# QKV stage of a transformer block kernel: another order of the blocks, and the last block's split and stores moved into the attention

**Trace summary.** How to read it: one execution, slowest core, us unless ns; L and a number is a source line. 1 busy time by engine, 2 the same in 40 slices (tenths; PEclk the granted TensorE clock), 3 DMA queues, 4 the chain that set the end, 5 groups by cost and what they waited for, 6 DMA issues and landing times. The chain is left out here.

```text
span 1845.6 us, 38270 instructions
## 1 busy us (share of the span) xinstructions
PE 1729.5 (94%) x14751; PEld 726.0 (39%) x14751; DVE 1601.5 (87%) x1949; ACT 1467.4 (80%) x2734; POOL 383.9 (21%) x561
## 2 busy tenths in 40 slices
PE   4699998779999999999999999999999999899998
PEld 3488776412222222222222222222222223477886
DVE  7466775879999999999999999999999999377665
ACT  2365564619999999999999999999999998656565
POOL 4266552300000000000000000000010000175665
PEclk9799998959999999999999999999999999999999
DMA  4463330220100010001000111010101110154442
GB/s 109 71 144 121 109 111 14 98 90 4 33 25 22 21 34 24 22 21 35 23 22 22 35 32 38 22 35 25 45 24 34 34 30 21 42 137 111 133 132 77
DMA packets 66612, 100.70 MB, mean 55 GB/s; under 512 B 12358, under 2 KB 34375, under 8 KB 65917
## 3 DMA queue, kind: packets, MB, share of 16 engines
q1 hardware_dynamic: 62177, 96.10, 18.8%
q10 hardware_dynamic: 4187, 2.12, 0.5%
q0 software_dynamic: 64, 0.04, 0.0%
HBM read 86.52 MB, written 11.30 MB: 53 GB/s over the span
## 5 line engine op out<-in xcount | busy, mean ns | idle before, releaser
L1239 DVE TENSOR_REDUCE at_mx<-ps 128x1 f32<-128x1024 f32 x1024 | 1167.9, 1213 | 18.7 <-PE ps L1168 18.6
L1127 ACT ACTIVATE at_prob<-ps 128x512 f32<-128x512 f32 x2048 | 1111.7, 595 | 65.3 <-PE ps L1192 44.9
L1204 PE MATMUL ps<-at_prob,vals 128*32 128x256 f32 x8192 | 655.5, 392 | 15.0 <-ACT at_sums L1132 15.0
L1168 PE MATMUL ps<-k_head,q_head 48*128 48x512 bf16 x2048 | 640.9, 389 | 19.8 <-PEq L790 13.6
L1192 PE MATMUL ps<-q_head,k_head 51*128 51x512 bf16 x2048 | 630.8, 383 | 5.4 <-ACT at_prob L1127 0.4
L1204 PEld LDWEIGHTS ps<-at_prob,vals 128*32 128x32 f32 x8192 | 162.3, 108 | 429.1 <-ACT at_prob L1127 403.8
L687 POOL TENSOR_TENSOR e_part<-e_silu,e_cw 128x512 f32<-128x512 f32 (+1 forms) x208 | 268.4, 1291 | 211.0 <-ACT e_silu L657 99.5
L1192 PEld LDWEIGHTS ps<-q_head,k_head 51*128 51x128 bf16 x2048 | 130.0, 93 | 435.2 <-ACT at_prob L1127 405.3
L700 DVE TENSOR_TENSOR ps<-e_part,ps 128x512 f32<-128x512 f32 (+1 forms) x208 | 144.6, 695 | 144.4 <-POOL e_part L687 141.8
L1057 POOL TENSOR_TENSOR at_mparts<-at_neg,at_zero 128x8 bf16<-128x8 f32 x64 | 12.9, 202 | 1104.3 <-DVE at_neg L1247 1104.3
L657 ACT ACTIVATE e_silu<-ps 128x512 f32<-128x512 f32 (+1 forms) x208 | 124.3, 597 | 124.3 <-PE ps L613 122.4
(11 more groups left out here) (255 smaller groups left out, 1171.7 us busy)
## 6 DMA issues: line engine op xcount, KB each, us to landing
e_cw<-comb_rows SPq DMA_DIRECT2D x80, 256.0 KB, 3.4
e_cw<-comb_rows SPq DMA_DIRECT2D x32, 224.0 KB, 3.2
e_cw<-comb_rows SPq DMA_DIRECT2D x32, 192.0 KB, 3.2
q_head<-q_rows SPq DMA_DIRECT2D x64, 96.0 KB
k_head<-k_rows SPq DMA_DIRECT2D x64, 96.0 KB
e_cw<-comb_rows SPq DMA_DIRECT2D x32, 160.0 KB, 2.9
e_cw<-comb_rows SPq DMA_DIRECT2D x48, 96.0 KB, 2.6
e_cw<-comb_rows SPq DMA_DIRECT2D x32, 128.0 KB, 3.2
```

The source lines that it names most:

```text
L1127: act.activation(prob[:, t % PROBS, c, :], ps[:, S + n % SRING, :], ACT.Exp).then_inc(exped, 1)
L1168: made = pe.matmul(ps[:, M + 2 * (r % MRING) + one, :], q[h % BUFS][HALF:HALF + KR, tile * P:(tile + 1) * P], k[h % BUFS][HALF:HALF + KR, ...
L1204: done_one = pe.matmul(ps[32 * j:32 * j + 32, O, half * HALF_BLK:(half + 1) * HALF_BLK], vals[h % BUFS][:, g, :], prob[:, t % PROBS, j // ...
L1239: dve.tensor_reduce(mx[u % BUFS][:, j // 2, j % 2:j % 2 + 1], ps[:, at:at + 2, :].rearrange("p a t -> p (a t)"), AX.X, ALU.max).then_inc(m ...
```

**Starting point.**

| | us |
|---|---|
| time, median of 3 (lowest, highest) | 1843.55 (1843.53, 1846.18) |
| the profiled execution: its time, its span | 1847.48, 1845.6 |
| normalising of the eight blocks begins on VectorE (L909) | 320.90, 330.27, 341.56, 346.06, 350.51, 354.95, 359.40, 363.85 |
| last loads of heads 1 and 2 issued (L962) | 390.45 |
| first turned maxima copied, and placed (L1139, L1088) | 400.93, 401.28 |
| busy over the span: PE, DVE, ACT, POOL | 1729.5, 1601.5, 1467.4, 383.9 |
| granted clock, 320 to 330, 330 to 340, 340 to 370, 370 to 400 us | 1.00, 0.69, 0.89 to 1.00, 0.50 |

**Task.**

```python
q = _rms_norm((x @ wq.T).reshape(b, s, HEADS, HEAD_DIM), q_norm_w)
k = _rms_norm((x @ wk.T).reshape(b, s, HEADS, HEAD_DIM), k_norm_w)
v = (x @ wv.T).reshape(b, s, HEADS, HEAD_DIM)
q = _apply_rope(q, rope_cos, rope_sin)   # turns only the last 508 tokens of each batch
k = _apply_rope(k, rope_cos, rope_sin)
q = q / math.sqrt(HEAD_DIM)
scores = jnp.einsum('bqhd,bkhd->bhqk', q, k)
attn = jax.nn.softmax(scores.astype(jnp.float32), axis=-1)
out = jnp.einsum('bhqk,bkhd->bqhd', attn, v).reshape(b, s, HIDDEN)
return out @ wo.T
```

**Patch.** The blocks are worked in the order 3, 0, 1, 2, 7, 4, 5, 6. The rotated ones are then the first and the fifth, and the first batch is complete with the fourth. For the eighth block worked, the QKV stage ends with its normalising: its cast stands at the start of ScalarE's attention program, its subtraction and its cast behind the second and the third reduction of VectorE, its subtractions on GpSimd behind the copies of the values, and its two stores between the loads of head 1 and head 2. Its buffers are lent by tiles of the attention that are still free. The buffers for the remainders are now two in place of three.

```diff
@@ -150,8 +150,6 @@
                          stats=stats, beside=nxt)
         qk_loaded = [sem(f"qk_loaded{i}") for i in range(BUFS)]
         qk_stored = [sem(f"qk_stored{i}") for i in range(3)]
-        qkv_phase(nc, sem, ps, xnT, (wqT, wkT, wvT), norm_w, head_mean, swap, rope, ident, v,
-                  q_rows, k_rows, q_head, k_head, qk_loaded, qk_stored)
         with ExitStack() as sums_ctx:
             def kept(name, shape, dt=F32):
 
@@ -160,8 +158,11 @@
             sums_stored = sem("sums_stored")
             late = Late(sem, kept, ps, x, stats, xnT, ident, gateT, logits, rank, combT, comb_rows[1], woT,
                         sum_rows, inv_rows, sums_stored)
+            last = LastBlock(sem, qk_stored, late, q_rows, k_rows)
+            qkv_phase(nc, sem, ps, xnT, (wqT, wkT, wvT), norm_w, head_mean, swap, rope, ident, v,
+                      q_rows, k_rows, q_head, k_head, qk_loaded, qk_stored, last)
             attention_phase(nc, sem, kept, ps, v, identb, q_head, k_head, vals, q_rows, k_rows, qk_loaded,
-                            qk_stored, sum_rows, sums_stored, late)
+                            qk_stored, sum_rows, sums_stored, late, last)
             expert_phase(nc, sem, "e3", ps, x, xnT, wgate, wup, wdown, comb_rows[1], late.comb_stored, ident,
                          q_head + k_head[:1], out_dram=out_dram, beside=late, sums_stored=sums_stored)
 
@@ -757,8 +758,12 @@
                 sp.wait_ge(stored, 16 * NB)
 
 
+QK_ORDER = [3, 0, 1, 2, 7, 4, 5, 6]
+TURNED = [m for m, n in enumerate(QK_ORDER) if n % BPS == BPS - 1]
+
+
 def qkv_phase(nc, sem, ps, xnT, weights, norm_w, head_mean, swap, rope, ident, v, q_rows, k_rows,
-              q_head, k_head, qk_loaded, stored):
+              q_head, k_head, qk_loaded, stored, last_block):
 
 
 
@@ -775,15 +780,11 @@
     cosed = sem("qk_cosed")
     sined = sem("qk_sined")
     roped = sem("qk_roped")
-    part0 = sem("qk_part0")
-    rest1 = sem("qk_rest1")
-    part1 = sem("qk_part1")
-    part2 = sem("qk_part2")
+    part0, rest1, part1, part2 = last_block.part0, last_block.rest1, last_block.part1, last_block.part2
     eps_set = sem("qk_eps_set")
     blocks_made = sem("qk_blocks_made")
 
-    turned_blocks = [n for n in range(NB) if n % BPS == BPS - 1]
-    ORDER = turned_blocks + [n for n in range(NB) if n not in turned_blocks]
+    ORDER = QK_ORDER
     FIRST_DONE = max(ORDER.index(n) for n in range(BPS))
     QK, V, MEAN, SWAP = 0, 4, 5, 7
     PARTS = 3
@@ -791,12 +792,12 @@
         def tb(name, shape, dt=F32):
             return tmp.enter_context(nc.sbuf_tensor("qk_" + name, shape, dt))
         sq = tb("sq", [P, 2, BLK])
-        same_head = tb("same_head", [P, HEADS, HD])
+        same_head = last_block.same_head
         rstd = tb("rstd", [P, 2, 2, BLK])
         eps = tb("eps", [P, 1])
-        qn = tb("qn", [P, 2, 2, BLK])
-        left = tb("left", [P, PARTS, 2, BLK])
-        parts = tb("parts", [P, PARTS, 2, 3, BLK], BF16)
+        qn = [tb("qn", [P, 2, BLK])[:], last_block.qn]
+        left = [tb("left", [P, 2, BLK])[:], last_block.left]
+        parts = [tb("parts0", [P, 2, 3, BLK], BF16)[:], last_block.parts, tb("parts2", [P, 2, 3, BLK], BF16)[:]]
         block = tmp.enter_context(nc.Block())
 
         @block.tensor
@@ -832,11 +833,12 @@
                               start=True, stop=True).then_inc(meaned, 1)
 
             def exchange(m):
+                at = 2 * TURNED.index(m)
                 for i in range(2):
                     pe.wait_ge(normed, 2 * m + i + 1)
-                    if m or i:
-                        pe.wait_ge(sined, 2 * m + i)
-                    pe.matmul(ps[:, SWAP, :], swap[:], qn[:, m % 2, i, :], start=True, stop=True).then_inc(swapped, 1)
+                    if at + i:
+                        pe.wait_ge(sined, at + i)
+                    pe.matmul(ps[:, SWAP, :], swap[:], qn[m % 2][:, i, :], start=True, stop=True).then_inc(swapped, 1)
 
             project(0)
             project_v(0)
@@ -845,7 +847,7 @@
                 if m < NB - 1:
                     project(m + 1)
                     project_v(m + 1)
-                if m < len(turned_blocks):
+                if m in TURNED:
                     exchange(m)
 
         @block.scalar
@@ -866,10 +868,8 @@
                 par = m % 2
                 if m >= 2:
                     act.wait_ge(normed, 2 * (m - 1))
-                if m == 2:
-                    act.wait_ge(roped, 2)
-                if m == 3:
-                    act.wait_ge(roped, 4)
+                if m - 2 in TURNED:
+                    act.wait_ge(roped, 2 * TURNED.index(m - 2) + 2)
                 for i in range(2):
                     act.wait_ge(meaned, 2 * m + i + 1)
                     act.activation(rstd[:, par, i, :], ps[:, MEAN + i, :], ACT.Ln, bias=eps[:]).then_inc(logged, 1)
@@ -878,10 +878,15 @@
                     act.activation(rstd[:, par, i, :], rstd[:, par, i, :], ACT.Exp, scale=-0.5).then_inc(inverted, 1)
                 if m < NB - 1:
                     square(m + 1)
-                act.wait_ge(roped if m < len(turned_blocks) else normed, 2 * m + 2)
+                if m == NB - 1:
+                    break
+                if m in TURNED:
+                    act.wait_ge(roped, 2 * TURNED.index(m) + 2)
+                else:
+                    act.wait_ge(normed, 2 * m + 2)
                 if m >= PARTS:
                     act.wait_ge(stored[m % PARTS], 16 * 2 * (m // PARTS))
-                act.activation(parts[:, m % PARTS, :, 0, :], qn[:, par, :, :], ACT.Copy).then_inc(part0, 1)
+                act.activation(parts[m % PARTS][:, :, 0, :], qn[par], ACT.Copy).then_inc(part0, 1)
 
         @block.vector
         def _(dve):
@@ -894,11 +899,11 @@
             def split(m):
                 at = m % PARTS
                 dve.wait_ge(part0, m + 1)
-                if m >= PARTS:
-                    dve.wait_ge(part2, 2 * (m - PARTS + 1))
-                dve.tensor_tensor(left[:, at, :, :], qn[:, m % 2, :, :], parts[:, at, :, 0, :], ALU.subtract).then_inc(rest1, 1)
+                if m >= 2:
+                    dve.wait_ge(part2, 2 * (m - 1))
+                dve.tensor_tensor(left[m % 2], qn[m % 2], parts[at][:, :, 0, :], ALU.subtract).then_inc(rest1, 1)
                 dve.wait_ge(rest1, m + 1)
-                dve.tensor_copy(parts[:, at, :, 1, :], left[:, at, :, :]).then_inc(part1, 1)
+                dve.tensor_copy(parts[at][:, :, 1, :], left[m % 2]).then_inc(part1, 1)
 
             dve.memset(eps[:], RMS_EPS).then_inc(eps_set, 1)
             keep_v(0)
@@ -906,44 +911,91 @@
                 par = m % 2
                 for i in range(2):
                     dve.wait_ge(inverted, 2 * m + i + 1)
-                    dve.scalar_tensor_tensor(qn[:, par, i, :], ps[:, QK + 2 * par + i, :], norm_w[:, i:i + 1],
+                    dve.scalar_tensor_tensor(qn[par][:, i, :], ps[:, QK + 2 * par + i, :], norm_w[:, i:i + 1],
                                              rstd[:, par, i, :], ALU.mult, ALU.mult).then_inc(normed, 1)
-                if m < len(turned_blocks):
+                if m in TURNED:
+                    if m >= 2:
+                        dve.wait_ge(part2, 2 * (m - 1))
                     for i in range(2):
                         dve.wait_ge(normed, 2 * m + i + 1)
-                        dve.tensor_tensor(left[:, m % PARTS, i, :], qn[:, par, i, :], rope[:, 0, :], ALU.mult).then_inc(cosed, 1)
+                        dve.tensor_tensor(left[m % 2][:, i, :], qn[par][:, i, :], rope[:, 0, :], ALU.mult).then_inc(cosed, 1)
+                    at = 2 * TURNED.index(m)
                     for i in range(2):
-                        dve.wait_ge(swapped, 2 * m + i + 1)
+                        dve.wait_ge(swapped, at + i + 1)
                         dve.tensor_tensor(rstd[:, par, i, :], ps[:, SWAP, :], rope[:, 1, :], ALU.mult).then_inc(sined, 1)
                     for i in range(2):
-                        dve.wait_ge(cosed, 2 * m + i + 1)
-                        dve.wait_ge(sined, 2 * m + i + 1)
-                        dve.tensor_tensor(qn[:, par, i, :], left[:, m % PARTS, i, :], rstd[:, par, i, :],
+                        dve.wait_ge(cosed, at + i + 1)
+                        dve.wait_ge(sined, at + i + 1)
+                        dve.tensor_tensor(qn[par][:, i, :], left[m % 2][:, i, :], rstd[:, par, i, :],
                                           ALU.add).then_inc(roped, 1)
                 if m < NB - 1:
                     keep_v(m + 1)
-                split(m)
+                    split(m)
 
         @block.gpsimd
         def _(pool):
-            for m in range(NB):
+            for m in range(NB - 1):
                 pool.wait_ge(part1, m + 1)
                 for i in range(2):
-                    pool.tensor_tensor(parts[:, m % PARTS, i, 2, :], left[:, m % PARTS, i, :], parts[:, m % PARTS, i, 1, :],
```

(65 more changed lines are left out.)

**After the run.** The edit hardly moved the run time (-0.38%).

| | before | after |
|---|---|---|
| median (lowest, highest), us | 1845.77 (1843.53, 1849.09), 5 runs | 1837.41 (1832.67, 1838.48), 5 runs |
| ratio to before, 95% interval | | 0.9962 [0.9944, 0.9981] |
| the profiled execution: time, span | 1847.48, 1845.6 | 1838.19, 1836.4 |

The kernel is faster by 0.38%, about 7.0 us (0.0038 x 1845.77), between 3.5 and 10.3 us by the interval. The two medians of five runs lie 8.4 us apart, inside the same interval; what follows goes by the ratios.

The account below looks back on a forecast made before the run. The prediction took the kernel to be bound by the sync engine's queue at the border of projection and attention, then by VectorE; 8.9 - 1.9 = 7.0 us gained gave 1836.6 us, within 1832.5 to 1841.0.

Parts of the forecast that it names:

- What sets the start of the attention: Border of projection stage and attention: the sync queue's last stores, behind head 0's twelve loads, end the stage; gain 8.9 us.
- the absolute 368.3 forecast for the first reduction: VectorE's first reduction in the attention, at 377.22 us before, was to come near 368.3 us.
- one pitch of 4.45 us sooner: Sync queue: first batch complete with the fourth block, so the twelve loads are issued at about 349 to 357 us.
- The prediction's sum: Whole kernel: 8.9 us gained at the border less 1.9 us given back by VectorE makes 7.0 us.
- What VectorE gives back: Between VectorE's first reductions, without slack: the moved subtraction and cast (1.23 and 0.69 us) cost 1.9 us.
- the rest hides: Attention: ScalarE, GpSimd and the sync queue take their part of the last block in time they idle through.
- the 10 us of room: Table's rows of the maxima, issued at 401.28 with loads until 390.7 us: 10 us left for two more stores.
- a start moved by some microseconds moves the end by as much: Attention: VectorE sets the pace, its 1024 reductions filling 1167.9 us with 18.7 us of idling, so the end follows the start.
- The width of the range: Projection stage: the rotated block in the middle may cost 2 us less or more, its matmuls meeting another clock.

**Why the prediction was right, and what it had not seen.**

**What sets the start of the attention.** The prediction took it that the sync queue ends the QKV stage, as the last stores stand behind the twelve loads of the first head, and that VectorE starts its reductions (they find the maxima of the scores) right after: a gain of 8.9 us at the border to the attention. The traces have 8.8 (from the first normalising to the first reduction 56.32 us before and 47.52 after). The stage now ends with the seventh block's stores at 364.2 us, 1.6 us behind the last normalising; the absolute 368.3 forecast for the first reduction came as 366.1 only because that execution reached the stage 2.3 us sooner. In both traces the first matmul of the attention waits for the end of the stage (PEq), not for data; before, then after:

```profile
376.17 1.86 PE L1168 MATMUL ps<-k_head,q_head 48*128 48x512 bf16 x4 [13.60 <-PEq L790]
```

```profile
365.06 1.86 PE L1223 MATMUL ps<-k_head,q_head 48*128 48x512 bf16 x4 [5.26 <-PEq L791]
```

The prediction said of the loads that they go out one pitch of 4.45 us sooner. That reason is wrong, though the time it gave for them is right: counted from the first normalising they begin at 27.87 us in place of 39.35, 11.5 us sooner, as the first batch is now complete ahead of the second rotated block and not behind it.

The main cause of the measured outcome is that the loads of the first head are issued one block sooner, ahead of the second rotated one, with the last block's stores out of the stage. The prediction named only one limit at the border, the sync queue; there are two, the end of that queue and the landing of the loads. With the work moved but the old order, the queue was done at 369.0 us and the first matmul still waited for the loads until 371.9: 1.4 us gained at the border, a time of 1.0003 [0.9992, 1.0014] of the one before. With the new order but nothing moved, the stage still waited for the last block's stores: 3.65 us gained, 0.9986 [0.9974, 0.9999]. The two sum to 5.0 us, and to 4.0 without 1.0 us that a better clock gave the second of them; the change has 8.8, because each alone leaves one of the two limits standing. With everything as in the changed kernel but the loads one block later, 2.6 of the 8.8 us are left, 1.0 of them again the clock's, and the kernel is at 0.9995 [0.998, 1.0009]. The prediction's sum came out right without the second limit, because the change clears both: the loads are through the queue at 353.9 us, 11 us ahead of the first matmul. That the step left out cost the sum nothing was luck: the prediction gave no reason why the loads would be there in time.

The Trainium skill (DMA: Bandwidth & Descriptors, Anatomy of one DMA — SWDGE (gpsimd) path) says that a DMA engine waits for no semaphore, the wait happens on the sequencer that issues. The trace agrees: before the change the loads waited in the sync queue for the stores of the first batch, from 357.9 to 360.25 us, and the sixth block's stores, ready at 361.8 (GpSimd's last piece of it), were issued at 367.7 behind them.

**What VectorE gives back.** Put at 1.9 us by the two durations (1.23 and 0.69), for want of any slack between the first reductions. It measured 1.65 us from the first reduction to the first maxima, as a following instruction starts up to 0.1 us before the one ahead has ended. That it is paid in full was shown by doing the same two operations on GpSimd: 8.9 us sooner at the border and 8.9 at the first maxima, and the two stretches alike within 0.1 us. That kernel took 0.9946 [0.9924, 0.9967] of the time before, the changed one 0.9962 [0.9944, 0.9981]; these overlap, so it is the trace that shows it.

**That the rest hides.** ScalarE, GpSimd and the sync queue were said to take their part of the last block in idle time. So they did: the attention's loads and the last block's stores are issued by 382.0 us, and the first maxima are placed at 391.81, with the 10 us of room that the prediction had read.

**That a start moved by some microseconds moves the end by as much.** This is the step that was too simple. Between the first and the second maxima 1.6 us more were lost in the changed kernel's trace (7.15 to 5.52), where TensorE ran at the granted clock of 0.50 for longer after the first scores: until about 410 us, 14 us behind them, and about 10 us behind them before the change. VectorE before, then after, in that stretch:

```profile
412.13 1.23 DVE L1239 TENSOR_REDUCE at_mx<-ps 128x1 f32<-128x1024 f32 x1 [0.79 <-PE ps L1168]
414.11 1.23 DVE L1239 TENSOR_REDUCE at_mx<-ps 128x1 f32<-128x1024 f32 x1 [0.75 <-PE ps L1168]
415.96 3.49 DVE L1239 TENSOR_REDUCE at_mx<-ps 128x1 f32<-128x1024 f32 x3 [0.64 <-PE ps L1168]
```

```profile
402.65 1.23 DVE L1294 TENSOR_REDUCE at_mx<-ps 128x1 f32<-128x1024 f32 x1 [0.79 <-PE ps L1223]
404.63 1.23 DVE L1294 TENSOR_REDUCE at_mx<-ps 128x1 f32<-128x1024 f32 x1 [0.76 <-PE ps L1223]
406.61 1.23 DVE L1294 TENSOR_REDUCE at_mx<-ps 128x1 f32<-128x1024 f32 x1 [0.75 <-PE ps L1223]
408.59 1.23 DVE L1294 TENSOR_REDUCE at_mx<-ps 128x1 f32<-128x1024 f32 x1 [0.76 <-PE ps L1223]
410.39 1.23 DVE L1294 TENSOR_REDUCE at_mx<-ps 128x1 f32<-128x1024 f32 x1 [0.58 <-PE ps L1223]
```

At the low clock one step of scores, maxima and weighing takes TensorE 1.98 us and VectorE waits for it; at the high clock VectorE is the slower one. Five gaps with 3.64 us in place of three with 2.18 are 1.5 of the 1.6 us. In the five other kernels traced, four of which have the moved work, the clock was back 8 to 10 us behind the first scores, with three gaps in each, so nothing says that the change brings the longer stretch; it reads as luck of one execution, and the ratio over all runs gives 7.0 us, near the border's 8.8 less VectorE's 1.7. That it is luck was not shown, as each kernel left one trace.

**The width of the range.** It was set by the rotated block, whose matmuls might meet another clock in the middle of the stage. The time came out even: from its normalising to the next block's is 11.3 us in either place (12.38 to 23.67 us after the first copy of v before, 25.58 to 36.90 after). But the clock it meets does differ. Between these two instants TensorE's granted clock was 0.50 for 6.8 us before and for 3.4 us after, and in the traces of the order alone and of the loads one block later it stayed at 1.00, and the same stretch took 10.3 and 10.4 us. VectorE's wait for the second of the two matmuls that the rotation needs, in the changed kernel and in that with the loads one block later:

```profile
347.57 0.69 DVE L925 TENSOR_TENSOR qk_rstd<-ps,rope 128x512 f32<-128x512 f32 x1 [2.23 <-PE ps L841]
```

```profile
345.01 0.69 DVE L925 TENSOR_TENSOR qk_rstd<-ps,rope 128x512 f32<-128x512 f32 x1 [1.28 <-PE ps L841]
```

So the doubt was sound, with 1.0 us in place of 2. The rest of what moved the time from one execution to another lay elsewhere: 2.3 us ahead of the stage between the two traces, 1.0 behind the last maxima, and the clock.

**What to carry to other kernels.**

At a border between two stages, list every event that the next stage's first instruction waits for, and by how much each is early, before pricing a change that moves one of them; where two stand close together, taking one away gains only the distance to the other (1.4 us with the work moved, 3.65 with the order changed), and both together more than the sum (8.8). A queue that issues in order is a resource like an engine: loads put into it for the next stage can hold up the stores that end this one. Work moved out of a stage into an engine that paces the next is paid in full, so ask which engine idles there; the same 1.2 and 0.7 us of VectorE were free on GpSimd, though longer.

**What the runs showed of the hardware.**

TensorE's granted clock stayed at 0.50 (1.2 GHz) through 32 us in which the profile calls the engine busy for 31.13, with pairs of 48x512 matmuls and one more of the same form behind each, and, in the changed kernel without the extra one, from 370 to 400 us, with 25.32 of 30 us busy. It came back to 1.00 (2.4 GHz) only after the scores and the weighing had begun, 8 to 14 us behind the first scores in the seven traces. The Trainium skill (TensorE: Matmul & The Clock Gate, Part 1) says that the gate goes by how busy the array has been recently; these rows show 31 busy us of 32 without a rise, and what brought the rise later no run here shows.

The landing of twelve loads can be long: with stores of two blocks issued right behind them, the first matmul that needs them ran 7.0 us after the end of the last issue, in two kernels alike, while the two stores ahead of the loads before the change had landed 2.4 us after the end of theirs. In one of the two kernels, that with the work moved alone, the 16 DMA engines moved 351 GB/s from 366 to 369 us, between that issue and that landing; that the crowding makes the landing long was not tested. Stores behind such loads land late too: with the order alone, those of the fifth block, issued by 359.2, let the last cast go at 366.98.
